# A two-layer block on one core: the last two experts by alternating blocks of 128 rows, squares on ScalarE, part of the convolution in narrower pieces

### What is the reference?

```python
z = einsum('bth,eh->bet', layernorm(x), w_in) + b_in        # 2 x 256 channels
ca, cb = causal_dw_conv(z[:, :256], w_a, b_a), causal_dw_conv(z[:, 256:], w_b, b_b)   # 64 taps
cat = concatenate([ca * sigmoid(cb), cb * sigmoid(ca)])
x = x + layernorm(einsum('bet,he->bth', cat, w_out) + b_out)
h = layernorm(x)
probs = softmax over tokens of (silu(h @ router_w1) @ router_w2)     # 16 experts
weights, tokens = top_k(probs, 64);  weights /= weights.sum()        # per sequence and expert
expert_out = (silu(h[tokens] @ w1) * (h[tokens] @ w2)) @ w3          # 256 -> 512 -> 256
x = x + layernorm(scatter_add(tokens, expert_out * weights))
```

### Which lines change?

The convolution's first half chunks, in three of the four ring slots, split each 64-wide stationary operand into two of 32. In the pipeline the squares of y are summed by ScalarE and its variance is formed on GpSimd, without the mean; the first search runs three steps per unit, and fillers on TensorE go. The last two experts alternate by blocks of 128 rows, and the final norm of batches 0 to 3 and the first stores stand between the blocks. Each square now waits for the one two before, since it writes one of two small buffers.

```diff
+
+
+def _last(n):
+
+    return E - 2 + n % 2, n % 2, n // 2
...
+    ACT_SQUARES = [2] * (B // 2) + [3] * (B // 2)
+    DVE_SQUARES = [NT - n for n in ACT_SQUARES]
+    square_v, square_a = ([sb(f"square_{n}{s}", [P, D]) for s in range(2)] for n in "va")
...
-        for k in range(NK - 1):
+        load_sums(0)
+        for k in range(1, NK):
             load_sums(k)
-        for b in range(2):
-            store_out(b)
-        load_sums(NK - 1)
-        for b in range(2, B):
-            store_out(b)
+            store_out(2 * k - 2)
+            store_out(2 * k - 1)
+        store_out(B - 2)
+        store_out(B - 1)
         sp.wait_ge(stored, 16 * B)
...
+        def scalars_y(u, s):
+            pool.wait_ge(y_squared, u + 1)
+            pool.tensor_scalar(vare[0][s][:, 0:ST], ssq[s][:, :], 1.0 / D, EPS, ALU.mult, ALU.add).then_inc(y_vare, 1)
+            pool.wait_ge(y_vare, u + 1)
+            pool.tensor_tensor(rstd[0][s][:, 0:ST], vare[0][s][:, 0:ST], mhalf[:, 0:ST], ALU.pow).then_inc(y_rstd, 1)
...
         def scalars_fin(b):
-            pool.wait_ge(fin_sq_v, b + 1)
-            pool.wait_ge(fin_sq_a, b + 1)
+            pool.wait_ge(fin_sq_v, sum(DVE_SQUARES[:b + 1]))
+            pool.wait_ge(fin_sq_a, sum(ACT_SQUARES[:b + 1]))
...
-        for k in range(NK):
-            add_rows(E - 2, E % 2, k, rowT[:, E - 2, :], NK * (E - 2) + k + 1)
-        add_rows(E - 1, 1, 0, rowT[:, E - 1, :], NK * (E - 1) + 1)
-        add_rows(E - 1, 1, 1, rowT[:, E - 1, :], NK * (E - 1) + 2)
-        add_rows(E - 1, 1, 2, rowT[:, E - 1, :], NK * (E - 1) + 3)
-        scalars_fin(0)
-        add_rows(E - 1, 1, 3, rowT[:, E - 1, :], NK * (E - 1) + 4)
-        for b in range(1, B):
+        for n in range(2 * NK):
+            le, ls, k = _last(n)
+            add_rows(le, ls, k, rowT[:, le, :], NK * (E - 2) + n + 1)
+            if n in (3, 5):
+                scalars_fin(n - 3)
+                scalars_fin(n - 2)
+        for b in range(4, B):
             scalars_fin(b)
...
                     cc = g * (PAIRS // 2) + c
+                    wide = BLK // 2 if g == 0 and s != HRING - 1 else BLK
                     for a in range(2):
-                        op = pe.matmul(ps[a * BLK:(a + 1) * BLK, 2 * s + g, c * W:(c + 1) * W],
-                                       hankel[s][:, :, a * PAIRS + cc],
-                                       zw[:, a, 0:W, q * PAIRS + cc], start=True, stop=True)
+                        for at in range(0, BLK, wide):
+                            op = pe.matmul(ps[a * BLK + at:a * BLK + at + wide, 2 * s + g, c * W:(c + 1) * W],
+                                           hankel[s][:, at:at + wide, a * PAIRS + cc],
+                                           zw[:, a, 0:W, q * PAIRS + cc], start=True, stop=True)
                 op.then_inc(conv_ready, 1)
...
         turn_h(NS - 2, 0)
         route2(NS - 3)
         route1(NS - 2)
+        turn_h(NS - 1, 1)
         route2(NS - 2)
-        busy_after(x1_bn, NS, 6)
-        busy_after(x1_rstd, NS, 6)
-        busy_after(x1_nmr, NS, 5)
...
+        def last_rows(n):
+            le, s, k = _last(n)
...
+            three(ps[:, 2 + 2 * s, :], [(rT_hi[s][:, c, at], rT_lo[s][:, c, at], w1_hi[s][:, c, :], w1_lo[s][:, c, :])
+                                        for c in range(DB)]).then_inc(last_gate_mm, 1)
+            three(ps[:, 3 + 2 * s, :], [(rT_hi[s][:, c, at], rT_lo[s][:, c, at], w2_hi[s][:, c, :], w2_lo[s][:, c, :])
...
+        def last_down(n):
+            le, s, k = _last(n)
+            pe.wait_ge(last_hlo, n + 1)
+            pe.wait_ge(w3_lo_ready, le + 1)
+            pe.wait_ge(yrow_ready, NK * (E - 3) + 2 + 2 * n if n < 2 else NK * (E - 2) + n - 1)
+            three(ps[:, 6 + s, 0:D], down_terms(s, k)).then_inc(y_mm, 1)
...
             down(e - 1, 1 - s)
         expert(1, 1)
         expert(2, 0)
-        _pairs(pe, 3, E - 1, expert)
+        expert(3, 1)
+        _pairs(pe, 4, E - 2, expert)
         last_rows(0)
-        down(E - 2, 0)
+        turn_rows(E - 1, 1)
+        down(E - 3, 1)
         last_turn(0)
-        last_rows(1)
-        last_down(0)
-        last_turn(1)
-        last_rows(2)
-        last_rows(3)
-        last_turn(2)
-        last_down(1)
-        last_turn(3)
-        last_down(2)
-        last_down(3)
+        for n in range(1, 2 * NK):
+            last_rows(n)
+            last_down(n - 1)
+            last_turn(n)
+        last_down(2 * NK - 1)
...
+        def square_y(u, s):
+            act.wait_ge(y_out, u + 1)
+            if u >= 1:
+                act.wait_ge(y_squared, u)
+            if u >= 2:
+                act.wait_ge(y_vare, u - 1)
+            for i in range(ST):
+                op = act.activation(y_square[:, i, :], ybuf[s][:, i, :], ACT.Square, accum_out=ssq[s][:, i:i + 1])
+            op.then_inc(y_squared, 1)
...
         def gate_step(n):
             if n == NS // 2 + LAST_STAGE:
                 keep_first_half()
+            if _on(n, 2):
+                square_y(n - 2, n % 2)
             if _on(n, 3):
                 norm_h(n - 3, (n - 3) % 2)
...
+        round_w3(E - 2, 0)
+        round_w12(E - 1, 1, 0, w1_hi, raw1)
+        round_w12(E - 1, 1, 1, w2_hi, raw2)
+        last_silu_of(0)
+        round_rows(E - 1, 1)
+        weigh(E - 3, 1)
+        last_round(0)
+        round_w3(E - 1, 1)
+        for n in range(1, 2 * NK):
+            last_silu_of(n)
+            if n in (5, 7):
+                squares(n - 4)
+            last_weigh(n - 1)
+            last_round(n)
+            if n in (4, 6):
+                squares(n - 4)
+        last_weigh(2 * NK - 1)
+        for b in range(4, B):
             squares(b)
...
+        SEARCH_STEP = 3
         def gate_step(n):
             if _on(n, 2):
                 bias_y(n - 2, n % 2)
             if _on(n, 3):
                 shift_of_h(n - 3, (n - 3) % 2)
-            if _on(n, 2):
-                stats_y(n - 2, n % 2)
             if _on(n, 0):
                 gates(n, n % 2, 0)
-            if _on(n, 2):
-                moments(ST, 0, n % 2, n - 2, y_bn, y_stats)
-                terms(ST, 0, n % 2, n - 2, y_stats)
-            if _on(n, 0):
                 gates(n, n % 2, 1)
+            if n >= NS - LAST_STAGE:
+                search(0, SEARCH_STEP * (n - (NS - LAST_STAGE)), SEARCH_STEP * (n - (NS - LAST_STAGE)) + 1)
             if _on(n, 2):
                 add_residual(n - 2, n % 2)
                 partial_x1(n - 2, n % 2)
                 moments(ST, 1, n % 2, n - 2, x1_bn, x1_stats)
                 terms(ST, 1, n % 2, n - 2, x1_stats)
             if n >= NS - LAST_STAGE:
-                search(0, n - (NS - LAST_STAGE), n - (NS - LAST_STAGE) + 1)
+                search(0, SEARCH_STEP * (n - (NS - LAST_STAGE)) + 1, SEARCH_STEP * (n + 1 - (NS - LAST_STAGE)))
             if _on(n, 4):
                 activate_router(n - 4)
...
         def drain():
             bias_y(NS - 2, 0)
             shift_of_h(NS - 3, 1)
-            stats_y(NS - 2, 0)
-            stats_done(NS - 2, 0)
-            search(0, 4, 6)
+            search(0, 12, 14)
             add_residual(NS - 2, 0)
             partial_x1(NS - 2, 0)
-            stats_done(NS - 2, 1)
+            stats_done(NS - 2)
             bias_y(NS - 1, 1)
+            activate_router(NS - 4)
             shift_of_h(NS - 2, 0)
-            stats_y(NS - 1, 1)
-            stats_done(NS - 1, 0)
-            activate_router(NS - 4)
-            search(0, 6, 7)
+            activate_router(NS - 3)
             add_residual(NS - 1, 1)
             partial_x1(NS - 1, 1)
-            stats_done(NS - 1, 1)
-            activate_router(NS - 3)
-            search(0, 7, 8)
+            stats_done(NS - 1)
+            search(0, 14, 16)
             shift_of_h(NS - 1, 1)
+            search(0, 16, 18)
             activate_router(NS - 2)
-            search(0, 8, 17)
+            search(0, 18, SEARCH)
             activate_router(NS - 1)
-            search(0, 17, SEARCH)
...
-        squares(0)
-        squares(1)
-        for b in range(2, B):
-            add_x1(b - 2)
+        split_w3(E - 2, 0)
+        split_w1(E - 1, 1)
+        split_w2(E - 1, 1)
+        last_hidden(0)
+        split_rows(E - 1, 1)
+        centre_w3(E - 1, 1)
+        last_split(0)
+        split_w3(E - 1, 1)
+        for n in range(1, 2 * NK):
+            last_hidden(n)
+            if n in (5, 7):
+                squares(n - 4)
+            if n == 6:
+                add_x1(1)
+            last_split(n)
+            if n in (4, 6):
+                squares(n - 4)
+            if n == 5:
+                add_x1(0)
+        add_x1(2)
+        add_x1(3)
+        for b in range(4, B):
             squares(b)
-        add_x1(B - 2)
+            if b > 4:
+                add_x1(b - 1)
         add_x1(B - 1)
```

More of the change, by code:

```diff
@@ L134, in sandwich_kernel @@
     nmr = [sb(f"nmr{s}", [P, ST]) for s in range(2)]
+    ssq = [sb(f"ssq{s}", [P, ST]) for s in range(2)]
     idx = sb("idx", [P, 2, CAP], U32)
```

(127 more changed lines are left out.)

### What does the profiler show before the change?

How to read it: one execution, slowest core, us unless ns; L and a number is a source line. 1 busy time by engine, 2 the same in 40 slices (tenths; PEclk the granted TensorE clock), 3 DMA queues, 4 the chain that set the end, 5 groups by cost and what they waited for, 6 DMA issues and landing times.

```text
span 571.8 us, 10761 instructions
## 1 busy us (share of the span) xinstructions
PE 520.4 (91%) x3715; PEld 462.6 (81%) x3715; DVE 395.1 (69%) x887; ACT 287.4 (50%) x514; POOL 248.1 (43%) x231
## 2 busy tenths in 40 slices
PE   7999999999999997578999999999999999999910
PEld 5788899988788886467799988899888999889810
DVE  4988535437899999794866776667866668764366
ACT  3555544453555552524555565655565554653442
POOL 1244000001221212357256677666686666745474
PEclk9999999999999999989999999999999999999965
DMA  9416977622343436404645676456675566733689
GB/s 244 124 37 144 212 226 216 203 76 68 117 133 127 130 110 202 149 10 123 200 93 147 166 185 157 99 136 167 174 174 119 110 162 169 183 37 38 103 224 334
DMA packets 64643, 83.33 MB, mean 146 GB/s; under 512 B 9824, under 2 KB 51680, under 8 KB 63584
## 3 DMA queue, kind: packets, MB, share of 16 engines
q1 hardware_dynamic: 51648, 65.30, 37.3%
q0 software_dynamic: 12288, 16.79, 17.1%
q10 hardware_dynamic: 672, 0.79, 0.5%
HBM read 60.44 MB, written 21.36 MB: 143 GB/s over the span
## 4 chain that ended last, share of the span: by engine, by line
PE 67%; issue 14%; DVE 7%; POOL 5%; DMA 4%; ACT 2%; POOLq 0%; DVEq 0%; ACTq 0%
PE ps L621 51%; PE ps L731 10%; POOL rstd L495 4%; PE ps L867 2%; DMA ffn_sum<-yrow,rowT 1%; DVE bn L1246 1%; DMA x_region<-in_L_attn_x 1%; DMA stage<-ffn_sum 1%; DVE idx L1427 1%; PE ps L631 1%; DVE zw L1425 1%; DVE zw L1430 1%; PE ps L766 1%; PE ps L785 1%; PE ps L755 1%
## 5 line engine op out<-in xcount | busy, mean ns | idle before, releaser
L495 POOL TENSOR_TENSOR rstd<-vare,mhalf 128x2 f32<-128x2 f32 (+1 forms) x40 | 30.4, 760 | 188.1 <-DVE vare L1259 188.1
L574 POOL DMA_INDIRECT ffn_sum<-yrow,sidx x48 | 78.0, 1625 | 46.9 <-ACT yrow L1159 39.6
L621 PE MATMUL ps<-rT_hi,w_hi 128*128 128x512 f32 (+1 forms) x248 | 95.4, 385 | 1.7 <-DVE hid L1583 0.9
L621 PE MATMUL ps<-rT_lo,w_hi 128*128 128x512 f32 (+1 forms) x248 | 94.9, 383 | 0.0
L621 PE MATMUL ps<-rT_hi,w_lo 128*128 128x512 f32 (+1 forms) x248 | 94.9, 382 | 0.0
L1583 DVE TENSOR_TENSOR hid<-ps,silu 128x512 f32<-128x512 f32 x60 | 41.5, 691 | 74.7 <-PE ps L621 63.2
L621 PE MATMUL ps<-w_hi,hid_hi 128*128 128x256 f32 x256 | 73.8, 288 | 0.0
L621 PE MATMUL ps<-w_lo,hid_hi 128*128 128x256 f32 x256 | 72.4, 283 | 0.0
L621 PE MATMUL ps<-w_hi,hid_lo 128*128 128x256 f32 x256 | 72.4, 283 | 0.0
L566 POOL DMA_INDIRECT stage<-ffn_tokens,gidx x48 | 53.8, 1120 | 21.1 <-issue 11.0
L766 PE MATMUL ps<-woutT,zw 128*128 128x256 f32 x256 | 60.3, 380 | 1.0 <-DVE zw L1379 1.0
(11 more groups left out here) (177 smaller groups left out, 1054.2 us busy)
## 6 DMA issues: line engine op xcount, KB each, us to landing
stage<-in_L_ffn_w SPq DMA_DIRECT2D x48, 512.0 KB, 5.1
x_region<-hankel_rows SPq DMA_DIRECT2D x16, 512.0 KB, 4.4
x_region<-in_L_attn_x SPq DMA_DIRECT2D x8, 512.0 KB, 4.6
x_region<-hankel_rows SPq DMA_DIRECT2D x32, 128.0 KB, 4.4
zw<-in_L_attn_x SPq DMA_DIRECT2D x16, 256.0 KB, 2.7
ffn_sum<-zeros SPq DMA_DIRECT2D x16, 256.0 KB, 2.5
ffn_tokens<-zw SPq DMA_DIRECT2D x16, 256.0 KB, 2.2
stage<-ffn_sum SPq DMA_DIRECT2D x8, 512.0 KB, 5.6
```

The costliest lines, as they stand in the source:

```text
L495: pool.tensor_tensor(rstd[k][s][:, 0:n], vare[k][s][:, 0:n], mhalf[:, 0:n], ALU.pow).then_inc(rstd_done, 1)
L574: pool.indirect_dma_start(out=acc_dram, out_offset=bass.IndirectOffsetOnAxis(ap=numbers[:, k:k + 1], axis=0), in_=yrow[s][:, k, :], in_off ...
L621: op = pe.matmul(o, a, m, start=n == 0, stop=n == len(todo) - 1)
```

### How long did it take before?

| | us |
|---|---|
| median of 3 runs | 574.48 (573.75 to 575.86) |
| the profiled execution's own time | 573.61 |
| its span | 571.8 |
| TensorE busy | 520.4 (91%) |
| VectorE busy | 395.1 (69%) |
| ScalarE busy | 287.4 (50%) |
| GpSimd busy | 248.1 (43%) |

### Faster or slower?

Run time went down by 1.5%.

The kernel takes 565.88 us (median of 4 runs, 565.39 to 567.7) against 574.35 us (median of 4, 573.75 to 575.86) for the one before: a ratio of 0.9854, 95% interval 0.9825 to 0.9884, or 8.5 us less. The profiled execution spans 564.3 us against 571.8.

The account below looks back on a forecast made before the run. It took TensorE to bound the convolution and fill the pipeline, and the last scatter and load to hold the end; 574.5 - 2 - 5 - 3 = 564.5, called 565 us, range 556 to 579.

Parts of the forecast that it names:

- -2 for the convolution: Convolution: 1024 matmul records become 1408, narrow ones at about half cost; stage keeps its length or loses a few us, counted -2.
- -5 for the pipeline with its drain: Pipeline after the convolution: statistics of y off VectorE, filler transposes gone, earlier search steps in VectorE's waits; together -5 us.
- -3 for the end: Last two experts interleaved: -6 us for less traffic after the last matmul, +3 for added work and waits; net -3.
- buys little while TensorE is full: Pipeline units: taking 0.76 + 0.26 us and one small operation per step off VectorE gains little, with TensorE always busy.
- about 2 for fewer operations of statistics on VectorE: Drain, where VectorE and GpSimd alternate: moving the statistics of y to ScalarE saves about 2 us over two units.
- 1.86 for the fillers that go: Drain: the filler transposes, 1.86 us of the chain, are removed.
- 1 to 2 for the earlier search steps: Pipeline with its drain: earlier search steps fill VectorE's waits, another 1 to 2 us gained.
- The strongest way to the other side: Convolution: column groups do not overlap, narrow matmuls cost 55.6 ns, 384 more records cost 21 us; kernel 588 us; slower 0.21.
- -6 for less traffic after the last matmul: End: first batches loaded, normed and partly stored while TensorE works, so less traffic follows its last matmul; about -6 us.
- +3 for 16 more transposes, waits of TensorE and GpSimd's norm scalars: End: 1.8 us of transposes, TensorE waits for silu and product, norm scalars may hold GpSimd before two scatters; +3 us.

### Why the total came out and its parts did not

The forecast was 565 us, with -2 for the convolution, -5 for the pipeline with its drain and -3 for the end. The measured time is 565.88 us against 574.35 before. That the total agrees is luck: by the traces the convolution gave 3.8 us, the pipeline with its drain 8.5, the start 0.8, and the end took 5.7 instead of giving 3. So all that comes ahead of the experts gave 6.1 us more than forecast and the end 8.7 less.

**The main cause.** The gain is made mostly in the pipeline and its drain, 8.5 us of 13.1, and the largest single part of the change is that VectorE no longer computes the statistics of y there. With them back on VectorE, and all else as changed, the kernel took 574.26 us, as long as the kernel before (574.35); the units then take 94.5 us instead of 88.8. With the old spread of the search and the statistics on ScalarE the units took 88.1 us, against 92.4 in the kernel before: 4.3 us for the statistics. The denser search takes 0.8 of it back, so the units give 3.6. The step is a move of 1.2 us per unit from an engine that is busy for 8.90 of 10 us, on which TensorE waits for the router's product, to one with room. The forecast said that this "buys little while TensorE is full", and that was wrong: TensorE at 10.00 of 10 was not full. Its records overlap and cover gaps. Its weight loads waited 5.7 us for VectorE in the units before and wait 2.2 after, 3.5 less, and they waited 7.9 with the statistics put back. The single costs do not add up to the gain: undoing one part costs 8.4 us for the statistics, 5.5 for the fillers with their order, 4.7 for the narrow pieces and 3.8 for the search, since some of them hide each other.

**The drain: size right, one term wrong.** The 5 us of the forecast were all looked for here: about 2 for fewer operations of statistics on VectorE, 1.86 for the fillers that go, 1 to 2 for the earlier search steps. The drain gives 4.9 (22.2 to 17.3 us), but the first term was wrong: with the statistics back the drain still took 16.9 us. The other two came. The last turn of h is 2.1 us sooner after what precedes it, most of it the fillers, and 1.9 us less pass between the last router matmul and the second search. The remaining 1.1 us are gained ahead of these, and no run isolates them. With the 17 fillers and the late turn of h restored the kernel took 571.36 us, with the old spread of the search 569.7.

**The convolution: direction right, size too small.** The forecast held that a record of half the width would cost about half if the column groups run side by side, by which the stage would keep its length, and counted 2 us. It cost 19.5 ns against 56, a third, and a half chunk went from 1.80 to 1.25 us. The stage got 3.8 us shorter; with all matmuls wide the kernel took 570.53 us, 4.7 more. The Trainium skill, in "TensorEngine Tiling (Array Packing)", Theoretical Speedup, gives up to 2x for a dimension of at most 64 and up to 4x for at most 32; the measured step between the two is 1.80 / 1.25 = 1.44 here. The Trainium skill says on the same page, under Key Properties, that a change of the tiling mode drains TensorE; the wide half chunk that follows a narrow one takes 1.92 us against 1.80, which agrees in direction. The strongest way to the other side, narrow records at the full 56 ns and 588 us, did not occur.

**The end: wrong in sign.** The forecast was 3 us of gain, from -6 for less traffic after the last matmul and +3 for 16 more transposes, waits of TensorE and GpSimd's norm scalars. The experts take 3.2 us more, which 1.8 us of transposes and one wait of 1.4 us make up. The stretch after the last matmul was to shrink and grew by 2.5 us. The relief itself came: the last scatter lands in 3.73 us instead of 8.03 and the load behind it in 4.17 instead of 5.33, 5.5 us together. What the sum left out is that this scatter leaves 11.0 us after the last matmul and not 3.0: 8.0 - 5.5 = 2.5. The last expert's block now follows the block of the other expert that adds to the same rows at one block's distance and waits for it to land. GpSimd waited 17.0 us for such landings, where it had waited none, and its norm scalars add 3.1 us between two scatters. With the end of the kernel before, and all else as changed, the kernel took 561.7 us, so the interleaving costs 4.2 us. With the wait taken away (by sending one expert's rows elsewhere) it took 561.98 us: the scatter left 8 us sooner, and half of that was lost again. For scatters land more slowly beside the loads and stores: in 7.1 to 7.6 us there, in 3.73 when they come last and few others move. By the Trainium skill, "DMA: Bandwidth & Descriptors", Issuing engines are not separate DMA queues, transfers of all issuing engines share the same 16 DMA engines; the trace agrees with these two numbers. The forecast named GpSimd's norm scalars as a cost but left out the landing of the scatter before.

What stays open: how much of the end's loss would go if the norm scalars of batches 2 and 3 did not stand between two scatters on GpSimd (they take 3.1 us there, but moving them was not tried), and where the 2.2 us lie by which the median with the statistics put back exceeds what its trace shows.

### What carries over to other kernels?

An engine that the profile shows as busy all the time is not proven to be the limit when its records overlap: look at what its weight loads wait for, and take work off the engine that is named there. When two producers that add to the same rows are interleaved, the wait between them moves from far apart to adjacent, and each landing enters the chain; sum those landings before counting the overlap as a gain. On an in-order queue, fillers and operations that wait for another engine hold everything behind them, so their price is the delay of what follows: the same 17 fillers with their place cost 1.86 us on the old chain and 4.9 us of drain in the new kernel.

### What did the runs show that was not expected?

- A record of a 128x32 stationary operand cost 19.5 ns against 56 for 128x64 with the same 64 moving columns in fp32: less than half for half the work, and here a change of width between half chunks is counted in.
- Fillers can themselves run at the lower clock. With them restored, 17 took 3.27 us where they took 1.86 before: TensorE had been idle for 2.00 us ahead of the matmul that precedes them, and the granted clock was 0.91 over 212 to 230 us against 1.00 in the new kernel, and 0.50 from 226 to 228. 3.27 / 17 = 192 ns each fits the 1.2 GHz level, 1.86 / 17 = 109 ns the 2.4 GHz level.
- Two edits of the drain that cost 5.5 and 3.8 us alone stand for only 4.9 us together: 22.2 us in the kernel before, which has both, and 17.3 with neither. In the kernel before, VectorE does three search steps (from 233.23, 234.61 and 235.98 us) while the fillers and the late turn of h hold TensorE. With the old search and no fillers, such steps delay the last router product by 1.8 us.
